# Second layer norm in four pieces, with work moved between engines and into gaps of the perceptron

**Profiler page.** The page is one execution under the profiler, slowest core; times in us unless marked ns, Lnnn a source line. Parts: engine busy times, 40 slices in busy tenths (PEclk is TensorE's granted clock), DMA queues, the critical chain, the costliest instruction groups (busy, mean ns, idle before and its releaser), DMA issues.

```text
span 947.7 us, 24324 instructions
## 1 busy us (share of the span) xinstructions
PE 848.4 (90%) x8837; PEld 534.8 (56%) x8837; DVE 683.1 (72%) x1624; ACT 307.9 (32%) x715; POOL 72.1 (8%) x139
## 2 busy tenths in 40 slices
PE   2367888888887889999999999999999999999997
PEld 1157777777777465455455554554555545555554
DVE  7859999999994476667667766666667666676664
ACT  1565767677675633111111122111101211111111
POOL 2212212122210200000000000000000000000000
PEclk9988999999999567999999999999999999999999
DMA  4443545454451300000000000000000000000001
GB/s 115 128 119 122 169 127 169 137 157 152 141 167 40 64 1 3 0 2 1 1 1 1 1 1 1 1 1 1 1 1 1 1 1 1 1 1 1 1 6 29
DMA packets 29861, 44.25 MB, mean 47 GB/s; under 512 B 15875, under 2 KB 16031, under 8 KB 29798
## 3 DMA queue, kind: packets, MB, share of 16 engines
q1 hardware_dynamic: 22200, 39.88, 13.3%
q0 software_dynamic: 4224, 1.90, 1.5%
q10 hardware_dynamic: 3374, 1.63, 0.7%
HBM read 41.26 MB, written 2.12 MB: 46 GB/s over the span
## 4 chain that ended last, share of the span: by engine, by line
PE 60%; DVE 1%; ACT 1%; issue 1%
PE ps L1338 52%; PE ps L1321 4%; PE ps L1356 3%; PE ps L1024 1%; DVE sum L1534 1%; ACT other L1457 0%; ACT hN L1444 0%; ACT bB L1444 0%; DVE ua L1594 0%; DVE ua L1572 0%; DVE hc L1597 0%; ACT hTp L1432 0%
## 5 line engine op out<-in xcount | busy, mean ns | idle before, releaser
L1338 PE MATMUL ps<-C,vs 125*128 125x500 f16 (+1 forms) x2625 | 515.8, 352 | 0.0
L1338 PEld LDWEIGHTS ps<-C,vs 125*128 125x128 f16 x2625 | 240.0, 98 | 239.1 <-issue 1.6
L1457 ACT ACTIVATE other<-ps 64x250 f32<-64x250 f32 (+1 forms) x195 | 71.4, 366 | 428.5 <-PE ps L1338 427.4
L688 DVE TENSOR_TENSOR hot<-digits,iotas 128x2560 f16<-128x2560 f16 x125 | 185.0, 1482 | 8.8 <-PE ps L757 7.1
L1534 DVE TENSOR_TENSOR sum<-ps,other 64x250 f32<-64x250 f32 (+1 forms) x195 | 78.9, 405 | 124.7 <-ACT other L1457 122.8
L757 PE MATMUL ps<-hot 128*128 128x125 f16 x1250 | 98.5, 225 | 36.6 <-DVE hot L688 29.4
L808 ACT ACTIVATE C<-ps 125x625 f32 (+1 forms) x125 | 89.9, 719 | 66.4 <-PE ps L757 65.0
L757 PEld LDWEIGHTS ps<-hot 128*128 128x128 f16 x1250 | 78.8, 100 | 49.2 <-issue 24.5
L536 ACT ACTIVATE C<-ps 125x500 f32 (+3 forms) x175 | 88.7, 540 | 16.6 <-PE ps L516 16.2
L510 PE MATMUL ps<-hs,C 125*128 125x129 f16 x625 | 71.3, 225 | 15.3 <-ACT stageh L543 15.3
L1572 DVE TENSOR_TENSOR ua<-ps,gv 125x256 f32<-125x256 f32 (+1 forms) x105 | 41.2, 392 | 36.5 <-PE ps L1356 36.1
(11 more groups left out here) (188 smaller groups left out, 618.7 us busy)
## 6 DMA issues: line engine op xcount, KB each, us to landing
fx<-in_edge_attr_dram SPq DMA_DIRECT2D x50, 352.0 KB, 3.6
fx<-in_edge_attr_dram SPq DMA_DIRECT2D x25, 384.0 KB, 3.8
fx<-in_edge_attr_dram SPq DMA_DIRECT2D x25, 320.0 KB, 3.6
dk<-in_dst_dram POOLq DMA_DIRECT2D x50, 5.5 KB, 3.3
xa<-in_x_dram ACTq DMA_DIRECT2D x1, 781.2 KB
h_dram<-xca SPq DMA_DIRECT2D x1, 781.2 KB
hin<-h_dram SPq DMA_DIRECT2D x1, 781.2 KB
hc<-in_x_dram SPq DMA_DIRECT2D x1, 781.2 KB
```

The source lines that it names most:

```text
L688: return nc.vector.tensor_tensor(nc_to, digit.unsqueeze(3).broadcast_to([P, blocks, 2, P, HALF]), both_iotas.unsqueeze(1).broadcast_to([P, ...
L1338: last = nc.tensor.matmul(ps[:, at:at + kn * T], source[:, k * 2 * D:(k + 1) * 2 * D], b.C[:, k * s.NP + k0 * T:k * s.NP + (k0 + kn) * T], ...
L1457: last = nc.scalar.activation(other[n % 2][to_row:to_row + D, 0:w], ps[row:row + D, at + k * T:at + k * T + w], ACT.Copy)
```

**Starting point.**

| what | value |
|---|---|
| median of three runs | 950.18 us (948.94 to 950.89) |
| the profiled execution's own time | 949.4 us |
| its span | 947.7 us |
| busy: TensorE / VectorE / ScalarE / GpSimd | 848.4 / 683.1 / 307.9 / 72.1 us |
| the perceptron's block in the span | about 309 to 360 us |

**Reference program.**

```python
h = jnp.maximum(_layernorm(x, axis=-1), 0.0)
x = x + L0(h, edge_attr, src, dst, ...)   # mean over edges, then the perceptron:
#   h = relu(_batchnorm(h @ W1 + b1)); h = relu(_batchnorm(h @ W2 + b2))
h = jnp.maximum(_layernorm(x, axis=-1), 0.0)     # the second layer norm
x = x + L1(h, edge_index, ...)            # three Chebyshev convolutions of order 6, each with relu
# norm = -dinv[row] * dinv[col], dinv = 1 / sqrt(degree) where degree > 0, else 0
```

**Patch.** The second layer norm goes in four pieces of two chunks (the last of one). VectorE keeps the adds, means, squares, variances and reciprocal roots; ScalarE multiplies by the reciprocal root and rectifies, tile by tile. GpSimd adds the residual, piece by piece. The root and reciprocal of the degrees move from the Chebyshev block to the end of the perceptron's. The weight spreads' products and maxima move ahead of the second product, and the degrees are dealt out as 3, 6 and 10 tiles (6 and 13 before). The turns back to nodes are issued as transposes.

```diff
-    halves = ((0, NCH // 2), (NCH // 2, NCH))
+    pieces = [(c, min(c + 2, NCH)) for c in range(0, NCH, 2)]
 # GpSimd
+            for piece in pieces:
+                i0, i1 = tiles_of(*piece)
+                pool.wait_ge(rect_made, i1)
+                cols = slice(i0 * D, i1 * D)
+                nc.gpsimd.tensor_tensor(b.hc[:, cols], b.hc[:, cols], b.hN[:, cols], ALU.add).then_inc(d.res_made, 1)
 # TensorE
-            degrees(nc, s, b, range(FIRST_DEGREES, FIRST_DEGREES + 6))
+            pe.wait_ge(abs_made, 1)
+            pe.wait_ge(ones_set, 1)
+            pe.wait_ge(z1_copied, NCH)
+            for layer in range(3):
+                last = nc.tensor.matmul(... b.onesf[0:D, 0:T], b.vabs[:, layer * K * D:(layer + 1) * K * D], ...)
+            last.then_inc(omega_summed, 1)
+            degrees(nc, s, b, range(FIRST_DEGREES, FIRST_DEGREES + 3))
             for n, (k0, kn) in enumerate(s.chunks):
 ...             # the second product
-            (the same spreads' products)
+            degrees(nc, s, b, range(FIRST_DEGREES + 3, FIRST_DEGREES + 9))
             for n, (k0, kn) in enumerate(s.chunks):
 ...
-                                            b.identf[0:D, 0:D], start=True, stop=True)
+                                            b.identf[0:D, 0:D], start=True, stop=True, is_transpose=True)
-            degrees(nc, s, b, range(FIRST_DEGREES + 6, G)).then_inc(d.deg_made, 1)
+            degrees(nc, s, b, range(FIRST_DEGREES + 9, G)).then_inc(d.deg_made, 1)
 # ScalarE
-            for turn, (c0, c1) in enumerate(halves):
-                layernorm_root(nc, act, s, b, b.stc, var_c, std_c, tiles_of(c0, c1), turn)
+            def rectify(piece):
+                act.wait_ge(rstd_c, piece + 1)
+                for i in range(*tiles_of(*pieces[piece])):
+                    cols = slice(i * D, (i + 1) * D)
+                    nc.scalar.activation(b.hN[:, cols], b.xcc[:, cols], ACT.Relu, scale=b.stc[:, 3 * G + i:3 * G + i + 1]).then_inc(rect_made, 1)
+            for piece, (c0, c1) in enumerate(pieces):
+                layernorm_root(nc, act, s, b, b.stc, var_c, std_c, tiles_of(c0, c1), piece)
+                if piece:
+                    rectify(piece - 1)
+            rectify(len(pieces) - 1)
+            act.wait_ge(d.deg_safe, 1)
+            nc.scalar.activation(b.degs[:, G:2 * G], b.degs[:, 0:G], ACT.Sqrt).then_inc(d.deg_root, 1)
 # VectorE: the spreads' maxima move ahead of the second batch norm's statistics; then, per piece,
+                link(nc.vector.tensor_reduce(mean, tiles3(x, D), AX.X, ALU.add))
+                link(nc.vector.tensor_scalar(mean, mean, 1.0 / D, None, ALU.mult))
+                link(nc.vector.tensor_tensor(tiles3(c, D), tiles3(x, D), wide(mean, D), ALU.subtract))
+                link(nc.vector.tensor_tensor(sq, c, c, ALU.mult))
+                nc.vector.tensor_reduce(var, tiles3(sq, D), AX.X, ALU.add).then_inc(var_c, 1)
+                if piece:
+                    root_inverse(piece - 1)
+            root_inverse(len(pieces) - 1)
 # and the degrees' maximum, root's reciprocal and mask, moved here from the Chebyshev block, where
-            nc.vector.tensor_tensor(b.hc[:, :], b.hc[:, :], b.hN[:, :], ALU.add).then_inc(res_made, 1)
 # also went
```

More of the change, by code:

```diff
@@ L200, in wide @@
     return ap.unsqueeze(2).broadcast_to([ap.shape[0], ap.shape[1], n])
[L203 to L221, removed]
 def layernorm_root(nc, act, s, b, st, variance_ready, std_ready, tiles=None, turn=0):
@@ L1064, in perceptron_phase @@
     omega_made, omega_banks = sem("omega_made"), (6, 7, 2)
-    halves = ((0, NCH // 2), (NCH // 2, NCH))
+    pieces = [(c, min(c + 2, NCH)) for c in range(0, NCH, 2)]
+    rstd_c, rect_made = sem("rstd_c"), sem("rect_made")
     def tiles_of(c0, c1):
@@ L1114, in _ @@
             linear_1(NCH - 1)
-            degrees(nc, s, b, range(FIRST_DEGREES, FIRST_DEGREES + 6))
+            pe.wait_ge(abs_made, 1)
+            pe.wait_ge(ones_set, 1)
+            pe.wait_ge(z1_copied, NCH)
+            for layer in range(3):
+                last = nc.tensor.matmul(ps[0:T, omega_banks[layer] * BANK:omega_banks[layer] * BANK + K * D], b.onesf[0:D, 0:T],
+                                        b.vabs[:, layer * K * D:(layer + 1) * K * D], start=True, stop=True)
+            last.then_inc(omega_summed, 1)
+            degrees(nc, s, b, range(FIRST_DEGREES, FIRST_DEGREES + 3))
             for n, (k0, kn) in enumerate(s.chunks):
@@ L1199, in _ @@
             batchnorm_dve(nc, dve, link, b, P, 0, var_1, std_1, bn1_made)
[L1200 to L1204, removed]
             dve.wait_ge(omega_summed, 1)
@@ L1212, in _, with root_inverse @@
             link(nc.vector.tensor_reduce(b.cmax[:, :], tiles3(b.cb[:, :], D), AX.X, ALU.max, apply_absolute_value=True))
-            dve.wait_ge(x_in, 16)
-            for turn, (c0, c1) in enumerate(halves):
+            dve.wait_ge(a1_made, NCH)
+            for n, (k0, kn) in enumerate(s.chunks):
+                dve.wait_ge(z2_copied, n + 1)
+                link(nc.vector.bn_stats(b.stats[0:D, 6 * n:6 * n + 6], b.hT[:, k0 * T:(k0 + kn) * T]))
+            batchnorm_dve(nc, dve, link, b, D, 3, var_2, std_2, bn2_made)
+            dve.wait_ge(x_in, 16)
+            def root_inverse(piece):
+                i0, i1 = tiles_of(*pieces[piece])
+                dve.wait_ge(std_c, piece + 1)
+                nc.vector.reciprocal(b.stc[:, 3 * G + i0:3 * G + i1], b.stc[:, 2 * G + i0:2 * G + i1]).then_inc(rstd_c, 1)
+            for piece, (c0, c1) in enumerate(pieces):
                 for n in range(c0, c1):
@@ L1220, in _ @@
                     dve.sem_inc(a2_used, 1)
-                layernorm(nc, dve, chain, s, b.hc, b.xcc, b.sqc, b.stc, b.hN, var_c, std_c, tiles_of(c0, c1), turn)
+                i0, i1 = tiles_of(c0, c1)
+                x, c, sq = (a[:, i0 * D:i1 * D] for a in (b.hc, b.xcc, b.sqc))
+                mean, var = (b.stc[:, k * G + i0:k * G + i1] for k in range(2))
+                link(nc.vector.tensor_reduce(mean, tiles3(x, D), AX.X, ALU.add))
[6 more added lines that the diff above has]
+            root_inverse(len(pieces) - 1)
+            safe, root, some = (b.degs[:, k * G:(k + 1) * G] for k in range(3))
+            dve.wait_ge(d.deg_made, 1)
+            found = ps[0:T, DEG * BANK:DEG * BANK + G]
+            nc.vector.tensor_scalar(safe, found, 1.0, None, ALU.max).then_inc(d.deg_safe, 1)
+            link(nc.vector.tensor_scalar(some, found, 0.5, None, ALU.is_gt))
+            dve.wait_ge(d.deg_safe, 1)
+            nc.vector.tensor_reduce(b.growth[:, 0:1], safe, AX.X, ALU.max).then_inc(d.deg_max, 1)
+            dve.wait_ge(d.deg_root, 1)
+            link(nc.vector.reciprocal(b.dinv[:, :], root))
+            link(nc.vector.tensor_tensor(b.dinv[:, :], b.dinv[:, :], some, ALU.mult))
 def chebyshev_phase(nc, s, b, A, sem, d):
@@ L1231, in chebyshev_phase @@
     x_made, x_seen, h_turned, h_copied = sem("x_made"), sem("x_seen"), sem("x_turned"), sem("x_copied")
-    lin_made, lin_used, b_copied, res_made = sem("lin_made"), sem("lin_used"), sem("b_copied"), sem("res_made")
+    lin_made, lin_used, b_copied = sem("lin_made"), sem("lin_used"), sem("b_copied")
     main_made, main_copied, summed = sem("main_made"), sem("main_copied"), sem("summed")
@@ L1235, in chebyshev_phase @@
     parts_made, max_made, max_all = sem("parts_made"), sem("max_made"), sem("max_all")
-    deg_safe, deg_root, deg_max = sem("deg_safe"), sem("deg_root"), sem("deg_max")
     deg_allmax, growth_made = sem("deg_allmax"), sem("growth_made")
@@ L1286, in _ @@
         def _(pool):
-            pool.wait_ge(deg_max, 1)
+            pool.wait_ge(d.deg_max, 1)
             nc.gpsimd.partition_all_reduce(b.growth[:, 1:2], b.growth[:, 0:1], T, RMAX).then_inc(deg_allmax, 1)
@@ L1441, in copy_linear @@
                 elif n == 0:
-                    act.wait_ge(res_made, 1)
+                    act.wait_ge(d.res_made, (NCH + 1) // 2)
                 for later, to in enumerate(bs):
@@ L1459, in copy_main @@
                 last.then_inc(main_copied, 1)
-            act.wait_ge(deg_safe, 1)
-            nc.scalar.activation(b.degs[:, G:2 * G], b.degs[:, 0:G], ACT.Sqrt).then_inc(deg_root, 1)
             for n in range(NCH):
@@ L1602, in finish @@
                                         ALU.max).then_inc(x_seen, 1)
[L1604 to L1610, removed]
-            nc.vector.tensor_tensor(b.hc[:, :], b.hc[:, :], b.hN[:, :], ALU.add).then_inc(res_made, 1)
-            dve.wait_ge(deg_root, 1)
-            link(nc.vector.reciprocal(b.dinv[:, :], root))
-            link(nc.vector.tensor_tensor(b.dinv[:, :], b.dinv[:, :], some, ALU.mult))
             link(nc.vector.memset(b.mx[:, 1:2], LN_TOP))
@@ L1659, in gnn_kernel @@
         w = record(weights_in=sem("weights_in"), h_in=sem("h_in"), eps_in=sem("eps_in"))
-        d = record(deg_made=sem("deg_made"))
```

(2 more changed lines are left out.)

**Outcome.** The kernel needs nearly the same time, 0.28% more.

The changed kernel takes 952.83 us (median of seven, 952.49 to 954.58) against 950.18 for the kernel before: ratio 1.0028, 95% interval 1.0018 to 1.0038. It is slower by 2.65 us.

The account below looks back on a forecast made before the run. TensorE bounds the Chebyshev layers, VectorE the perceptron's second half, where the change acts. Boundary +0.2 us, plus 0.4 for delayed second product: +0.6, less about 0.5 for transposes; predicted 950.3 us, 947.9 to 952.8.

Parts of the forecast that it names:

- the spreads ahead of the second product may delay it; I add 0.4 us: Before the second product: 2.2 + 2.1 us of degrees start at 322.84, against 4.19 from 321.16 before; adds 0.4 us.
- the first add comes no earlier than 339.25: Second norm's start: transposes shorten, but six tiles of degrees (4.2 us) replace 2.2 us of spreads, so no earlier add.
- The 13.7: Second norm on VectorE, first add to last variance: about 4.0 us per eight-tile piece, three times, and 1.5 for the last.
- less about 0.5 for transposes at the full clock: Turns back to nodes: transposes become shorter than 1.63 us a chunk, taking about 0.5 us off the sum.
- GpSimd's residual takes twice VectorE's 1.82 us: Residual's last pieces behind the norm: GpSimd estimated at twice VectorE's 1.82 us for the whole, ending near 358.4.
- VectorE sets the end: Perceptron's second half: VectorE works almost without a gap from 343.08 to 358.20 us; TensorE starts the next block at 360.08.
- The longer tail: Behind the last variance: eight tiles rectified 2.4 us, degrees' root, reciprocal and product 0.8, about 358.0; residual ends near 358.4.
- VectorE did get shorter: Second norm: VectorE loses the first half's scaling and maximum (0.96 + 0.56) to ScalarE, as 25 small activations.
- The work taken out of the head of the next block: Chebyshev block's head: root, residual and degree work was not on the path; the chain goes TensorE, ScalarE copies, TensorE.
- strongest way to the other side: Norm's tail: rectifying takes 0.2 us a tile and GpSimd keeps up, boundary 2.4 us sooner, 947.8 us.
- either way: Head of the next Chebyshev block: the clock is 0.50 there both before and after the change.

Follow-up runs that it names:

- the fifth kernel: The changed kernel with three tiles of degrees moved from between spreads and second product (six after the product, thirteen after the turns): 951.51 us, against 950.71 for the kernel before.

**Why the prediction was wrong.**

The forecast was 950.3 us, no change, within 947.9 to 952.8. The kernel became slower: 952.83 us, against 950.18 before.

**Main cause.** Two of the change's moves cost time, and they are about equally large. With the order of weight spreads, degrees and second product put back, the changed kernel took 949.83 us (949.98 for the kernel before beside it), so the order cost 2.80 us; with the residual put back on VectorE it took 950.19, so GpSimd's residual cost 2.44 (each good to about 1.3 us). With both put back it took 947.98: the remaining parts save 2.00 us. The forecast had sized the order's cost at 0.4 us and had not seen the larger part of the residual's.

In the profiles the steps can be laid side by side up to the start of the next block, which the forecast's steps put at 360.28 us and the trace shows at 362.58. The norm's first add comes 1.50 us later than the steps imply (341.90 against 340.4), the norm from there to its last variance takes 1.46 more (15.16 against 13.7), and the tail behind it 0.14 more (4.44 against 4.3); the step from the last work to the next block is 0.80 shorter (1.08 against 1.88).

**The step "the spreads ahead of the second product may delay it; I add 0.4 us"** was the term that was most mis-sized. Measured, the product started 4.13 us later (329.41 against 325.28) and the norm's first add 2.65 later (341.90 against 339.25). The clock was missed: the spreads' 2.2 us was read where they stood, at the full clock of 2.4 GHz; in front of the product the granted clock was 0.50, in the kernel before too (324 to 326 us), and they took 4.20. The delay counts only beyond the time in which ScalarE is still busy with the first batch norm, up to 329.11 us, and the product's first result takes about 2 us. By the forecast's own figures the product would have started at 327.14 (322.84 + 2.2 + 2.1), its first result would have come just as ScalarE came free, and 0.4 would have been ample; with the spreads 2.0 us longer ScalarE idled 2.26. With the three tiles of degrees (2.18 us) moved away and the spreads alone in front it idled 0.16, and the kernel took 1.85 us less (951.51 beside 950.71 for the kernel before). About 0.95 us of the order's cost is left over by that, and its cause stays open; the last section shows that the clock may have a part in it. In the kernel before, six tiles stood in front without harm, since they began 2 us earlier than the spreads could: the spreads wait for ScalarE's absolute values.

**The step "the first add comes no earlier than 339.25"** named a bound, and the sum went on from another value without saying how it came about: 354.1 for the last variance, less 13.7 for the norm, puts the first add at 340.4, not at 339.25. It came at 341.90. The 13.7 was short as well: the norm took 15.16 us in the change, of which 0.96 is the wait for GpSimd told below, and 14.2 with the residual put back on VectorE.

**The step "less about 0.5 for transposes at the full clock"** had its reason wrong. In the change TensorE turned the tiles at a granted clock of 0.50 (340 to 344 us), as it did before. The turns did become shorter at that clock: 0.22 us a tile (4.46 us for 20) against 0.41 (10.4 us for 25). Up to the first add that gave 0.30 us: from the start of the first turn it is 1.20 us (340.70 to 341.90), where it was 1.50 (337.75 to 339.25).

**The step "GpSimd's residual takes twice VectorE's 1.82 us"** was close for its own time: 1.53 + 1.26 + 1.54 = 4.33 us, against 3.64. What was missed is its price for VectorE. The square of the third piece started 0.43 us after GpSimd's add and took 1.65 us instead of 0.69, ending 0.55 us after the add did (354.83 against 354.28): it made next to no headway while GpSimd ran. The small product of the degrees' root took 0.65 instead of 0.19 beside the last add. With the residual on VectorE both were back at 0.69 and 0.19 us. The Trainium skill's page "SBUF — State Buffer", section "SBUF: two separate sides", says that a VectorE operation with two inputs from SBUF and a GpSimd operation share a port pair as an exclusive lock, and that whichever starts second waits. The trace agrees: the difference with two inputs that was already running when GpSimd's add began kept its 0.69 us, and that add took 1.53 us where the next took 1.26; the operations with one input and the reduction beside the second add were not stretched (0.17 and 0.18 us, as with the residual on VectorE).

**The step "VectorE sets the end"** was a misreading. VectorE ended at 358.20 and the next block began at 360.08; the 1.88 us between were taken for the price of the boundary. They were not: TensorE's 325 products for the degrees ran until 359.76. Where VectorE is the last, the boundary costs about 0.5 us (0.53 with the new order alone, 0.51 with the residual put back), and 1.08 after GpSimd's last recorded add. VectorE had some 1.35 us to spare in the kernel before. The row of the next block's first turn held the hint: TensorE had been idle for only 0.32 us. This misreading made the forecast too slow, and so hid part of what the other steps missed: by the measured price, GpSimd ending at 358.4 would have put the next block at about 359.5 (358.4 + 1.08), earlier than the 360.08 before.

**What was right.** The longer tail was there, and of about the forecast shape: eight tiles rectified in 2.00 us (2.4 forecast), GpSimd's residual last to end, and 4.44 us from the last variance to that end (4.3 forecast). VectorE did get shorter: from first add to last variance 14.2 us with the residual put back, against 16.7 in the kernel before. The work taken out of the head of the next block was indeed off its path: from TensorE's start there to ScalarE's first copy of the products it is 2.47 us before (360.08 to 362.55) and after (362.58 to 365.05). The "strongest way to the other side", 947.8 us if rectifying takes 0.2 us a tile and GpSimd keeps up, is close to what the change takes without its two costs (947.98), but that is luck: there GpSimd does not add at all, and a tile takes 0.25 us.

**The clock in the next block** was 0.50 "either way", as said, but for how long differed: it rose 9.0 us into the block before (369.1 - 360.08) and 10.9 after (373.4 - 362.58), and the first eight large products took 3.49 us instead of 2.59. That is the last 0.9 us of the 3.4 by which the two profiled spans differ: 2.5 at the block's start and 0.9 here. It is one pair of executions: in the seven profiled kernels the rise came 9.0 to 12.2 us into this block, and the last section shows how it wanders elsewhere.

**What to carry to other kernels.**

A duration is carried to a new place only with the granted clock of that place: the same products took 2.20 us at 1.00 and 4.20 at 0.50. Work that fills a gap on one engine is free only up to the moment at which the next engine needs that engine's result; compute that moment, here ScalarE's end at 329.11 us, before choosing how much to put in front. And adds handed to GpSimd are not free for VectorE: check which two-input VectorE operations they will run beside, and whether a block boundary waits for the last one.

**What the runs showed of the hardware.**

The moment at which TensorE's clock rises differed between two kernels whose TensorE program is the same up to that moment. In the kernel before, the second product started at 325.28 us and the clock rose about 2.9 us later; in the change with the order put back it started at 324.58 and the clock rose about 9.1 us later (at 333.7), and the last ten of its records took 6.28 us instead of 4.18. Timelines, first the kernel before, then the change with the order put back:

```profile
329.85 4.18 PE L1120 MATMUL ps<-z,W2t 128*64 128x500 f32 x10 [1.26 <-ACT hT L1174]
```
```profile
329.06 6.28 PE L1106 MATMUL ps<-z,W2t 128*64 128x500 f32 x10 [0.88 <-ACT hT L1160]
```

The Trainium skill's page "TensorE: Matmul & The Clock Gate", Part 1, says that the transition point varies from run to run; these rows agree that it is not fixed. Here it moves one profile by 2 us, as much as the effects under study, and the single times of the kernel before spread from 947.76 to 951.36 us over 33 runs. Verdicts of this size need the medians.

The times of the kernel before go with the mean clock that TensorE was granted over the run. Of the 33 runs, 12 had a mean of 0.963 and a median of 949.36 us, and 21 had 0.960 and 950.32; of the 17 runs beside the fifth kernel, 4 had 0.963 (948.55 us) and 13 had 0.960 (950.96). In the four kernels with the spreads ahead of the second product, none of 41 runs had more than 0.961. In the change with the order put back, 8 of 11 had 0.963; with both put back, 7 of 11 had 0.962. Compared at 0.960 alone, the new order on the kernel before costs 1.5 us (951.86 against 950.32) instead of 1.88. So the order's cost may be in part a matter of when the clock rises, and not of ScalarE's idle time alone; no run separates the two.

The clock also stayed at 0.50 through 4.20 us of spreads in which TensorE's row shows no idle time and through the 2.18 us of degrees behind them, and rose only 3.1 us into the product that followed (332.5 - 329.41).
